# Zeroing by ScalarE, weight rests by VectorE, none by GpSimd, and more filling matmuls in the routing

### Which function is being tuned?

```python
x = L0_attn_a_x                                    # (4, 1024, 128)
x = x + attn_a(_layernorm(x), ...)                 # linear attention, 8 heads: (q @ k.T) @ v, no softmax
x = x + ffn(_layernorm(x), Wg, W1, W2, W3)
x = x + attn_b(_layernorm(x), ...)                 # 16 heads, softmax
x = x + ffn(_layernorm(x), Wg, W1, W2, W3)

def ffn(x, Wg, W1, W2, W3):                        # 8 experts, D = 128, H = 352
    scores = xt @ Wg.T
    topk_scores, topk_idx = jax.lax.top_k(scores, 2)
    y = ((silu(xt @ W1[e].T) * (xt @ W2[e].T)) @ W3[e].T)   # for every expert e
    out = sum over the two chosen e of topk_scores * y[e]
```

### What was edited?

`k_pad` and `v_all` are zeroed by ScalarE in the first routing, behind the load of the Silu table, instead of by GpSimd in the first attention. The rests of the weights are computed by VectorE in the first routing, one expert at a time, three experts ahead of the top 2 and five behind the copy of the table; TensorE waits for all of them ahead of the expert loop. GpSimd keeps only the zeroing of the tails of `hid`. In both routings the filling matmuls go from 1 to 4 ahead of the ranks, from 2 to 3 ahead of the table, and from 1 to 3 ahead of the gathered tokens.

```diff
@@ class Padded
+    def zero_by_scalar(self, done):
+        one = self.c.ident[:, 0:1]
         for pads in self.k_pad:
             for pad in pads:
-                self.nc.gpsimd.memset(pad[:].bitcast(F32), 0.0).then_inc(done, 1)
-        half = TILES // 2
-        for a in (0, half):
-            self.nc.gpsimd.memset(self.v_all[:, a:a + half], 0.0).then_inc(done, 1)
+                self.nc.scalar.activation(pad[:], one.broadcast_to([P, N]), ACT.Copy, scale=0.0).then_inc(done, 1)
+        for t in range(TILES):
+            rows = self.v_all[:, t].rearrange("p h r -> p (h r)")
+            self.nc.scalar.activation(rows, one.broadcast_to([P, NB * STRIP]), ACT.Copy, scale=0.0).then_inc(done, 1)
@@ attention_a, gpsimd
             padded.zero(zeroed)
-            for n in range(W_CHUNKS):
-                at = w_chunk(n)
-                pool.wait_ge(w_high, n + 1)
-                nc.gpsimd.tensor_tensor(c.w_in[:, at].bitcast(F32R), c.w_in[:, at], c.w_high[:, at].bitcast(F32), ALU.subtract).then_inc(zeroed, 1)
@@ feed_forward
-    WARM_RANK, WARM_TABLE, WARM_GATHER = 1, 2, 1
+    WARM_RANK, WARM_TABLE, WARM_GATHER = 4, 3, 3
+    W_EARLY = 3
@@ scalar
             nc.scalar.activation(silu_warm[:], c.ident[:, 0:1], ACT.Silu)
+            if first:
+                padded.zero_by_scalar(pads_zeroed)
@@ vector
+            def split_weights(lo, hi):
+                for e in range(lo, hi):
+                    nc.vector.tensor_tensor(c.w_in[:, e].bitcast(F32R), c.w_in[:, e], c.w_high[:, e].bitcast(F32), ALU.subtract).then_inc(w_low, 1)
             for t in range(HALF, T):
                 norm.apply(c.xn[:, t, :], t).then_inc(xn_ready, 1)
+            if first:
+                split_weights(0, W_EARLY)
...
             own.did(nc.vector.tensor_copy(token_at[:], p_table[:, 0:CODES]))
+            if first:
+                split_weights(W_EARLY, E)
             dve.wait_ge(weight_table_ready, 1)
@@ tensor
             keep_warm(nc, bank[7][:], xnt[:, 0:CHUNK], WARM_GATHER)
             pe.wait_ge(expert_ready, 1)
+            if first:
+                pe.wait_ge(w_low, E)
```

More of the change, by code:

```diff
@@ L537, in feed_forward @@
         x_high = sem("x_high")
+        if first:
+            pads_zeroed = sem("pads_zeroed")
+            w_low = sem("w_low")
         x_low = sem("x_low")
```

### Where does the old version spend its time?

The page is one execution under the profiler, slowest core; times in us unless marked ns, Lnnn a source line. Parts: engine busy times, 40 slices in busy tenths (PEclk is TensorE's granted clock), DMA queues, the critical chain, the costliest instruction groups (busy, mean ns, idle before and its releaser), DMA issues. The chain is left out here.

```text
span 337.3 us, 5797 instructions; the slowest of 8 cores (334.5 to 337.3 us)
## 1 busy us (share of the span) xinstructions
PE 299.0 (89%) x1956; PEld 224.3 (67%) x1956; DVE 234.9 (70%) x595; ACT 151.2 (45%) x321; POOL 78.3 (23%) x85
## 2 busy tenths in 40 slices
PE   8485688999999997688999999999999976899894
PEld 3362546999999994344666666676666543799893
DVE  4649583687778875489888797988970355488672
ACT  2340500333333333469658767676778430234331
POOL 9385205233333100106201103000000023433200
PEclk9899565699999999599999999999999969599999
DMA  7980101111000100000200200110000000312800
GB/s 191 313 287 1 64 0 31 23 25 26 20 21 23 18 0 2 0 1 19 45 0 3 57 7 2 24 41 3 0 2 0 2 32 16 39 21 23 23 2 31
DMA packets 4125, 12.15 MB, mean 36 GB/s; under 512 B 1057, under 2 KB 1698, under 8 KB 3842
## 3 DMA queue, kind: packets, MB, share of 16 engines
q1 hardware_dynamic: 2882, 9.30, 9.5%
q0 software_dynamic: 1216, 2.49, 6.2%
HBM read 9.16 MB, written 1.05 MB: 30 GB/s over the span
## 5 line engine op out<-in xcount | busy, mean ns | idle before, releaser
L1146 DVE TENSOR_REDUCE s_row_max<-s_bank 128x1 f32<-128x512 f32 x128 | 80.6, 684 | 14.0 <-PE s_bank L1275 13.9
L1085 ACT ACTIVATE s_prob<-s_bank 128x512 f32<-128x512 f32 x128 | 69.0, 607 | 30.5 <-PE s_bank L1303 29.8
L1303 PE MATMUL s_bank<-s_q_st,k_pad 128*128 128x256 f32 x256 | 55.2, 304 | 0.8 <-ACT s_whole L1072 0.6
L1303 PEld LDWEIGHTS s_bank<-s_q_st,k_pad 128*128 128x128 f32 x256 | 42.9, 189 | 18.1 <-ACT s_prob L1085 8.5
L583 POOL DMA_INDIRECT f_x_slot<-x_rows,f_x_index x38 | 36.4, 958 | 78.9 <-ACT f_y_parts L624 52.8
L1275 PE MATMUL s_bank<-k_pad,s_q_st 128*128 128x512 f32 x128 | 52.4, 422 | 2.0 <-DVE s_row_max L1146 1.5
L723 DVE COPY f_turned<-f_bank 128x512 f32<-128x512 f32 (+2 forms) x44 | 27.2, 619 | 30.9 <-PE f_bank L810 28.9
L796 PE MATMUL f_bank<-w_high,f_x_parts 128*128 x152 | 40.8, 353 | 1.2 <-issue 0.7
L829 PE MATMUL f_bank<-f_spread,f_y_parts 128*128 128x512 f32 (+1 forms) x152 | 37.8, 370 | 0.5 <-DVE f_y_parts L737 0.5
L612 ACT ACTIVATE hid<-f_bank 128x352 f32<-128x352 f32 x38 | 17.6, 463 | 42.4 <-PE f_bank L796 42.3
L616 ACT ACTIVATE f_x_parts<-f_turned 128x128 fp32r<-128x128 f32 x38 | 11.8, 311 | 54.3 <-DVE f_turned L723 54.3
(11 more groups left out here) (158 smaller groups left out, 389.7 us busy)
## 6 DMA issues: line engine op xcount, KB each, us to landing
w_in<-in_w_in SPq DMA_DIRECT2D x2, 1408.0 KB, 14.0
w_out<-in_w_out SPq DMA_DIRECT2D x2, 768.0 KB
k_pad<-s_k_st SPq DMA_DIRECT2D x12, 128.0 KB, 2.4
pack_b<-in_pack_b SPq DMA_DIRECT2D x1, 777.0 KB
f_x_slot<-x_rows,f_x_index POOLq DMA_INDIRECT x38, 2.9
x<-in_x SPq DMA_DIRECT2D x2, 256.0 KB, 4.5
x_rows<-xn SPq DMA_DIRECT2D x2, 256.0 KB, 3.4
pack_first<-in_pack_first SPq DMA_DIRECT2D x1, 320.0 KB, 4.2
```

The lines of the kernel that those rows point to most:

```text
L1085: nc.scalar.activation(prob[n % (2 * GH)][:].rearrange("p a q -> p (a q)"), e_bank(n)[:], ACT.Exp, scale=SCALE).then_inc(exp_done, 1)
L1146: nc.vector.reduce_max(row_max[u % 2][:, t, h, half:half + 1], p_s[n % RING][:], AX_X).then_inc(max_done, 1)
L1303: last = nc.tensor.matmul(e_bank(n)[:, a * UQ:(a + 1) * UQ], k_pad[g % 2][h][:, first:first + P], q_st[g][:, at:at + UQ], start=True, stop ...
```

### How long did it take before?

| what | value |
|---|---|
| median of 3 runs | 339.24 us (339.07 to 340.48) |
| the profiled execution | 339.12 us, span 337.3 us |
| PE, DVE, ACT, POOL busy, share of the span | 89%, 70%, 45%, 23% |
| ScalarE idle ahead of its first `f_x_parts` of the first stage | 16.8 us |
| VectorE waits for the first scores of the first routing | 2.08 us |
| second of the first attention's output projections ends (PE L433) | 26.52 us |
| first gathered tile turned by TensorE (L810) | 57.00 us |
| ScalarE: `w_high` 128x2816 / `xnt` 128x512 | 2.54 us / 0.60 us |
| VectorE: `f_slot_weight` 128x384 / `f_at_row` 128x512, each | 0.51 us / 0.63 us |

### What did the forecast say?

The prediction took a serial chain through VectorE as the bound, with TensorE and its clock behind; 339.2 - 6.0 + 0.3 + 2.7 + 3.4 - 2.5 - 1.8 = 335.3 us, lowered to 334.8 us, range 331.0 to 337.6 us.

### Faster or slower?

Change in run time: +0.76%.

The kernel after takes 342.15 us (median of 7 runs, 341.64 to 342.83) against 339.24 us before; the ratio is 1.0076 with a 95% interval of 1.0054 to 1.0098. The change makes the kernel slower by 2.9 us. Some executions fall in a slower state, with a lower granted clock on one die; every median and ratio in this document is of the others.

What follows compares the result with a forecast made beforehand.

Steps and rivals of the forecast that it cites:

- The gain at the first attention: End of first attention: VectorE's two bias additions fall from 6.42 to 1.4 us, so the first routing starts 6.0 us earlier.
- ScalarE's zeroing was hidden: First routing: ScalarE's zeroing takes 13 us, inside its idle 16.8 us.
- The price of the rank fillers: Ahead of the ranks: four filler pairs make the ranks 2.7 us later in the first routing, 3.4 us in the second.
- The step that the five late subtractions on VectorE hide while the gather lands: First routing, behind the table: five subtractions of about 0.9 us each hide during the gather; all eight cost +0.3 us.
- The step that more filling at table and gather hides in waits: Both routings, at table and gather: added filling matmuls hide in waits and should let expert loops start at full clock.
- The give-back: Expert loops: starting at full clock instead of 0.50 returns 2.5 us in the first and 1.8 us in the second.
- the clock might hold through the first routing: First routing: TensorE idles less ahead of it, so the clock may partly hold; forecast lowered from 335.3 to 334.8 us.
- The rival of the prediction: Both routings: clock stays at half, fillers cost 5.3 and 6.7 us, nothing returned, about 345 us; slower by over 0.5%: 0.06.

### Why was the prediction wrong?

The change was forecast to bring 339.2 us down to 334.8 us; it took 342.15 us. The main cause of the loss is the four filling matmuls ahead of the ranks, which run mostly at half clock and lie on the path. With all of the change but these (1 instead of 4 at the ranks) the kernel takes 0.9916 of the time before; with the engine moves (zeroing to ScalarE, rests to VectorE) and these alone it takes 1.0095; the whole change takes 1.0076. Their price was in the forecast, near its size. What the forecast missed is what was to pay for it: three other terms, each named below, and a spread between the cores that it had no term for. "With the moves alone" below means the engine moves with the old numbers of fillers, 1, 2 and 1; it took 0.9922.

- **The gain at the first attention was right.** With GpSimd quiet the two bias additions take 1.29 us instead of 6.42 us, and the first routing was forecast to start 6.0 us earlier; it started 6.5 us earlier (30.0 against 36.5 us, medians of the cores).
- **ScalarE's zeroing was hidden, as forecast**: it took 11.9 us and had ended by 48.5 us on all eight cores, with the whole change and with the moves alone, and ScalarE then idled 7.2 us or more until the first gathered tile reached it.
- **The price of the rank fillers was sized about right.** Forecast were 2.7 and 3.4 us, measured 2.2 and 3.4 us (8.2 to 10.4 us and 5.0 to 8.4 us from the start of each routing to the ranks).
- **The step that the five late subtractions on VectorE hide while the gather lands, for +0.3 us in all, failed.** They were checked against VectorE's own idle time, not against GpSimd, which writes the gather at that moment. The first gather took 5.01 us instead of 1.15 us, and the first gathered tile came 2.2 us later behind the ranks with the moves alone (13.0 to 15.2 us) and 2.8 us later in the whole change. With the late subtractions left out of the moves alone, the gather took 1.14 us, the tile came 13.0 us behind the ranks, the first loop was 0.8 us shorter, and the kernel took 335.4 us against 338.5 us. The same prediction had read the opposite direction of this contention, GpSimd's subtraction beside VectorE's additions, from the trace before. The Trainium skill, SBUF — State Buffer, "Who interferes with whom", says that a VectorE instruction with two SBUF inputs contends with a GpSimd instruction that reads SBUF, that the shared ports are an exclusive lock, and that issue order decides who blocks. The trace agrees in both directions: before the change VectorE's additions ended 1.15 us after GpSimd's subtractions (31.19 against 30.04 us), after it the gather ended 1.00 us after VectorE's subtractions (54.27 against 53.27 us). The same section infers that such a VectorE instruction leaves GpSimd's writing of descriptors alone; which part of the gather was held up, that writing or the reading of its indices from SBUF, no run here shows.
- **The step that more filling at table and gather hides in waits failed, but only beside the rank fillers.** In the second routing the three gather fillers took 4.52 us on six cores and put the tile 1.3 us later (8.7 to 10.0 us); on the slowest core the granted clock was 0.59 from 286 to 290 us, as they ran. On the two cores where they took 2.82 us the tile came 8.6 and 8.8 us behind the ranks. With the rank fillers back at 1 they took 2.82 us, TensorE still waited 0.15 to 0.46 us for the tile to land, and it came 8.9 us behind the ranks: there they did hide. They had been given no cost at all. In the first routing they can hold the tile too: without the late subtractions it still came 14.6 us behind the ranks, against 13.0 us with one gather filler.
- **The give-back was mis-sized.** Loops that start at full clock were to return 2.5 and 1.8 us; they returned 0.9 us each (81.0 to 80.1 us, 47.9 to 47.0 us). With the rank fillers at 1 and the others at 3, the loops returned nothing (81.8 and 49.0 us), and nor did they with the rank fillers alone (81.9 and 48.4 us); a loop is shorter only where both kinds of filler stand. In the kernel before with all the new fillers the first loop was 79.2 us, so the mechanism exists and returns 1.8 us of the 2.5 us there; the late subtractions take about 1 us of it back (79.1 us without them, 80.1 us with them). It pays less than it costs: the fillers alone make the kernel before 2.0% slower.

Term by term, in medians of the cores, the measured change is -6.5 us at the start, +2.2 and +3.4 us at the ranks, +2.8 and +1.3 us at the tiles, -0.9 us in each loop and +0.2 us in the softmax attention: +1.6 us, where the forecast's terms add up to -3.9 us. Of these 5.5 us, 2.5 us lie at the first tile, 2.5 us in the loops and 1.3 us at the second tile; start, ranks and attention together came out 0.8 us better. A further 0.5 us was taken off the forecast because the clock might hold through the first routing; it did not, as the slowest core was granted 0.50 from 36 to 40 us. And the forecast had no term for the spread of the cores: the slowest lies 2.2 us above the median core after the change (339.6 against 337.4 us) and lay 0.9 us above it before (337.3 against 336.4 us), so 1.3 us of the loss are not in the medians. With 5.5 and 0.5 us that makes 7.3 us, and the forecast missed by 7.35 us.

From the moves alone to the whole change, the medians give +2.5 and +3.4 us at the ranks, +0.6 and +1.4 us at the tiles, -1.6 and -1.0 us in the loops: +5.3 us (-0.4 us at the start and +0.5 us in the softmax attention cancel). Timed, 1.0076 less 0.9922 of 339.24 us is 5.2 us. The moves gain 0.8%, 2.6 us, where the forecast had them at 5.7 us.

The rival of the prediction, a clock at half through both routings and about 345 us, had the right sign, but not the reason in full: the clock did rise during or just behind the rank fillers, only late.

The slowest core counts, and the price is not the same on every core. After the change, core 5 had its second ranks 5.6 us behind the start of the routing where six cores had them 8.3 to 8.6 us behind. Timeline of core 5:

```profile
268.02 0.41 PE L772 MATMUL f_bank<-pack_first,xn 128*128 128x128 f32 x2 [1.68 <-PEq L893]
...
270.49 3.68 PE L146 MATMUL f_bank<-f_xnt 128*128 128x512 f32 x8
273.60 0.59 PE L783 MATMUL f_bank<-f_running,f_ones 128*128 128x48 f32 x1
```

Windows of core 5:

```profile
268.00:272.00 4.00, 3.39 (x16) 2.18 (x17) 2.88 (x22) 2.72 (x6) 1.19 (x4) 1.00 0.19 66
272.00:276.00 4.00, 4.00 (x13) 1.85 (x12) 1.97 (x12) 0.00 (x0) 0.00 (x0) 1.00 0.00 0
```

Windows of core 3, the slowest, in the same stage:

```profile
270.00:274.00 4.00, 2.41 (x12) 2.01 (x12) 1.53 (x14) 1.99 (x5) 1.89 (x5) 0.78 0.19 66
274.00:278.00 4.00, 4.00 (x7) 1.93 (x8) 1.90 (x15) 0.73 (x2) 0.00 (x0) 0.50 0.00 0
278.00:282.00 4.00, 4.00 (x10) 1.76 (x10) 1.34 (x8) 0.00 (x0) 0.00 (x0) 0.87 0.00 0
...
286.00:290.00 4.00, 3.97 (x7) 1.35 (x5) 0.00 (x0) 0.00 (x0) 3.19 (x4) 0.59 0.17 47
```

Where the clock was still at 1.00 (2.4 GHz), the four fillers took 3.68 us, near the 3.4 us priced for full clock; where it had fallen to 0.50 (1.2 GHz), 6.09 us. In the four profiled kernels with four rank fillers, none, one or two of the eight cores had their second ranks 5.6 us behind the start, never more, so the time follows the others.

What decides whether a core keeps its clock at the entry of a routing stays open.

### What carries over to other kernels?

A filling matmul ahead of a dependent one is free only if all of them end before its input is ready, reckoned at half clock, since that is the state in which fillers are wanted; here one call fitted into the wait, and four put the ranks 2.2 and 3.4 us late on the median core. Before work goes to VectorE for a wait, look at what GpSimd does in that wait, above all at the gathers that the wait is for. And time two changes of one patch apart: here the engine moves alone brought 0.8%, and the fillers on top of them cost 1.5%.

### What did the runs show of the hardware that was not expected?

Five back-to-back VectorE subtractions of 128x704 with both inputs in SBUF (4.08 us) held up an indirect gather of GpSimd that began 0.07 us after them: 5.01 us instead of 1.15 us, on every core and in every kernel that had them. Shorter VectorE work at the head of the first expert loop did not do so: the gathers there took 0.94 to 1.06 us.

On the slowest core the granted clock was 0.50 from 274 to 278 us, under the rank fillers of the second routing, and only then rose (0.87 over 278 to 282 us), so these fillers paid the slow price first: 6.09 us for four, against 3.68 us on a core whose clock was at 1.00. The Trainium skill, TensorE: Matmul & The Clock Gate, "What's actually happening", puts it that the default state is throttled and activity releases it; the rise under the row of fillers agrees. Ahead of the stretch at 0.50, TensorE had been busy for 1.92 us of the 4 us from 268 to 272 us. The clock fell again, to 0.59 over 286 to 290 us, though TensorE had been busy for 5.67 us of the 6 us before, in part with the table's small matmuls; why it fell there stays open.

A lift of the mean granted clock, 0.914 to about 0.944 over the cores, went with a kernel that was 0.8% slower: the mean clock says nothing of whether the matmuls it speeds up are ones that anybody reads.
